# Eight-core transformer block: SyncE waits for x to land before it issues the columns and the later transfers

**Profile.** One profiled execution on the slowest core, in us unless ns is written; L12 is line 12 of the kernel. 1 busy time (PEld: TensorE's weight loads), 2 busy tenths in 40 slices (PEclk: granted clock), 3 DMA queues, 4 the chain that ended last, 5 costly groups with the idle time before them and its releaser, 6 DMA issues.

```text
span 137.7 us, 2459 instructions; the slowest of 8 cores (136.7 to 137.7 us)
## 1 busy us (share of the span) xinstructions
PE 129.9 (94%) x827; PEld 116.2 (84%) x827; DVE 104.7 (76%) x245; ACT 78.3 (57%) x147; POOL 69.3 (50%) x86
## 2 busy tenths in 40 slices
PE   6969999999997999999999999999999999997991
PEld 5759999999885787995988898999898887985990
DVE  2049999776875999399999999798487587765762
ACT  0065989945757499968379675802637046502720
POOL 4003669997459796589907274195923400026000
PEclk9999999999999999999999999999999999999999
DMA  4899999800000969800000000000000000000002
GB/s 112 202 300 273 326 358 309 312 5 7 0 2 19 271 234 361 264 0 0 0 0 5 0 2 0 0 5 0 0 0 0 5 0 0 0 0 2 7 0 76
DMA packets 3037, 11.91 MB, mean 86 GB/s; under 512 B 336, under 2 KB 848, under 8 KB 2384
## 3 DMA queue, kind: packets, MB, share of 16 engines
q1 hardware_dynamic: 3024, 11.74, 27.4%
HBM read 11.48 MB, written 0.26 MB: 85 GB/s over the span
## 4 chain that ended last, share of the span: by engine, by line
PE 84%; DMA 6%; DVE 3%; issue 2%; POOL 2%; ACT 1%; DVEq 0%; SPq 0%; ACTq 0%
PE ps L918 66%; PE ps L909 11%; DMA x<-in_x 6%; PE ps L954 3%; PE ps L996 1%; POOL rstd L495 1%; PE ps L1086 1%; PE ps L933 1%; DVE stats L692 1%; PE ps L1167 1%; DVE x L754 1%; ACT xn L381 0%; ACT xTh L555 0%; POOL vare L489 0%; DVE mv L697 0%
## 5 line engine op out<-in xcount | busy, mean ns | idle before, releaser
L489 POOL TENSOR_SCALAR vare<-mv 128x2 f32<-128x2 f32 (+1 forms) x14 | 3.5, 252 | 32.2 <-DVE mv L697 32.0
L519 POOL TENSOR_TENSOR x<-x,rowc 128x512 f32<-128x512 f32 x10 | 13.8, 1389 | 5.2 <-DVE xn L384 2.8
L595 ACT ACTIVATE hh<-ps,cols 128x512 fp32r<-128x512 f32 x16 | 11.1, 691 | 9.3 <-PE ps L918 8.7
L692 DVE BATCH_NORM_STATS2 stats<-x 128x6 f32<-128x256 f32 x26 | 9.8, 416 | 7.1 <-DMA x<-in_x 6.9
L381 ACT ACTIVATE xn<-x,shift,rstd 128x256 f32<-128x256 f32 x14 | 7.7, 603 | 8.2 <-POOL shift L501 8.2
L334 POOL TENSOR_TENSOR wo_l<-wo_raw,wo_h 128x1024 fp32r<-128x1024 f32 x3 | 7.4, 2480 | 9.4 <-ACT wo_h L532 9.4
L358 DVE TENSOR_TENSOR hl<-ps,hh 128x512 fp32r<-128x512 f32 x16 | 10.5, 684 | 1.0 <-ACT ps L596 0.7
L555 ACT ACTIVATE xTh<-ps 128x512 fp32r<-128x512 f32 (+1 forms) x10 | 5.5, 557 | 10.0 <-PE ps L954 10.0
L596 ACT ACTIVATE ps<-ps,cols 128x512 f32<-128x512 f32 x16 | 10.6, 660 | 0.0
L495 POOL TENSOR_TENSOR rstd<-vare,mhalf 128x2 f32<-128x2 f32 (+1 forms) x14 | 9.8, 701 | 0.6
L933 PE MATMUL ps<-ones 128*128 128x512 f32 x25 | 8.5, 484 | 1.3 <-DVE ones L670 1.3
(11 more groups left out here) (208 smaller groups left out, 426.8 us busy)
## 6 DMA issues: line engine op xcount, KB each, us to landing
wo_raw<-in_wo SPq DMA_DIRECT2D x1, 2048.0 KB, 11.0
x<-in_x SPq DMA_DIRECT2D x1, 1024.0 KB, 7.7
rowc<-in_rows SPq DMA_DIRECT2D x1, 1024.0 KB, 15.9
f1raw<-in_f SPq DMA_DIRECT2D x1, 1024.0 KB, 17.8
f2raw<-in_f SPq DMA_DIRECT2D x1, 1024.0 KB, 19.6
w0a_raw<-in_w0a SPq DMA_DIRECT2D x1, 512.0 KB, 9.5
w0b_raw<-in_w0b SPq DMA_DIRECT2D x1, 512.0 KB, 10.8
w1a_raw<-in_w1a SPq DMA_DIRECT2D x1, 512.0 KB, 12.1
```

The lines of the kernel that those rows point to most:

```text
L519: nc.gpsimd.tensor_tensor(xs, xs, bias.to_broadcast([P, 2, C]), ALU.add).then_inc(biased, 1)
L595: nc.scalar.activation(hh[e][:, f, :], bank, func, bias=bias)
L692: last = nc.vector.bn_stats(stats[:, n % 8, i, :], x[:, t, :])
```

**Timings so far.**

| | us |
|---|---|
| time, median of 3 runs (139.46 to 139.81) | 139.52 |
| time of the profiled execution | 139.47 |
| its span, slowest core (all cores 136.7 to 137.7) | 137.7 |
| granted TensorE clock, all cores | 0.998 to 1.000 |
| busy: PE, DVE, ACT, POOL | 129.9, 104.7, 78.3, 69.3 |

**Reference program.**

```python
x = L0_attn_x                                                   # (2, 1024, 256) f32
x = x + _L0_attn_ref(_layernorm(x), w_qkv, w_proj, b_proj)      # linear attention, 8 heads of 32, relu on q and k
x = x + _L0_ffn_ref(_layernorm(x), Wg, W0a, b0a, W0b, b0b, W1a, b1a, W1b, b1b)   # two experts, top one kept
x = x + _L1_attn_ref(_layernorm(x), Wq, bq, Wk, bk, Wv, bv, Wo, bo)   # softmax over 128 x 128 features, 16 heads
x = x + _L1_ffn_ref(_layernorm(x), w1, b1, w2, b2)              # weights made ternary, gelu
return x

def _L0_attn_ref(x, w_qkv, w_proj, b_proj):
    ...
    q, k = relu(to_heads(q)), relu(to_heads(k))
    vk = jnp.einsum('bhen,bhdn->bhed', v_pad, k)
    out = jnp.einsum('bhed,bhdn->bhen', vk, q)
    out = out[:, :, :-1] / (out[:, :, -1:] + EPS)
    return out @ w_proj.T + b_proj
```

**Modification.** One wait is put into SyncE's program. The issues of wk, x and wq stay where they were; the columns and everything behind them are issued once x has landed, in the order that they had.

```diff
             load("wk", wk)
             sp.dma_start(x[:], x_in).then_inc(x_in_s, 16)
             load("wq", wq)
+            sp.wait_ge(x_in_s, 16)
             sp.dma_start(cols[:], columns[:, P:]).then_inc(cols_in, 16)
             load("wv", wv)
             load("proj", wproj)
```

**Estimate beforehand.** The prediction took the landing of x to bound the kernel where the change acts: 139.5 us less 0.3 us for an earlier x, nothing for the later transfers, gives 139.2 us, with 138.5 to 139.9 us in 8 of 10 cases.

**Effect.** Change in run time: +1.9%.

The changed kernel takes 142.56 us (140.86 to 142.75, 4 runs) against 139.49 us (139.40 to 139.81, 4 runs); the ratio over these runs is 1.0189, with a 95% interval of 1.0108 to 1.027 (the two medians alone give 1.022). The kernel is slower, by 1.1 to 2.7%. The profiled execution is the quickest of the four, 140.86 us with a span of 139.0 us on core 1.

The account below looks back on a forecast made before the run.

Parts of the forecast that it names:

- x bounds the start: At the start TensorE's transposes wait for x's landing, so an earlier x moves the end nearly one for one, 0.9 us at most.
- The wait brings x forward by 0.3 us: In the DMA queue, 0.1 MB fewer later transfers go ahead of x's last bytes: 0 to 0.4 us, taken as 0.3 us.
- The bias row lands at about 15.5 us, in time: Behind the wait, the bproj row's landing goes from 14.0 to about 15.5 us; GpSimd takes it at 15.61 us.
- GpSimd has idle time around the bias, so a late row is taken up: GpSimd takes the bproj row at 15.61 us with idle time before and behind it, so none reaches the chain.
- The strongest way to the other side: Bproj lands over 1.5 us later than thought, GpSimd holds the third pair's norm steps, TensorE waits for keys: about 140.4 us.
- Slower: The whole kernel's time turns out slower than before, beyond the band of within 0.3%; chance 0.13.

**Why the prediction was wrong.**

The prediction was a gain of 0.3 us, to 139.2 us, from an x that lands sooner, with every other transfer late but in time. Measured was a loss of 3.1 us, to 142.56 us. **The main cause is the late landing of one 128 KB transfer, the row of projection biases: 17.6 us instead of 14.2 us (means of the 8 cores). GpSimd's bias step waits for it, and the layer norm steps behind it in GpSimd's list wait too, so that TensorE has to stop for up to 1.8 us near 24 us; where it stood still longest its clock could fall for about 3 us as well.** Making that row late without any wait in SyncE's program lengthened the cores by 1.02 ± 0.36 us; issuing it first behind the wait left no loss (-0.26 ± 0.13 us).

**x bounds the start: right for the slowest core, not for all.** From the start of TensorE's transposes of x to the end of the span, the kernel before took 128.4 to 128.7 us on all eight cores, so an earlier start does move the end one for one. But TensorE waited for x on four cores only, 1.1 us on the slowest (core 7). On the other four its matmuls on the tile of ones lasted until x had landed, and two of these had spans of 137.5 us, against 137.7 us of the slowest. By these spans, an x 0.3 us earlier on every core would have taken about 0.2 us off that execution, an estimate.

**The wait brings x forward by 0.3 us: not seen in x's landings.** The argument was that 0.1 MB of later transfers, moved before x had landed, had delayed it by up to 0.4 us. (Its sum counts wk and x as 1.28 MB; in the unit of the rates they are 1.31 MB, which leaves 0.07 MB and 0.3 us.) Over the traces of four kernels with the wait x landed at 8.51, 8.47, 8.44 and 8.34 us (means of 8 cores each), over four without it at 8.57, 8.43, 8.36 and 8.53 us: 8.44 against 8.47 us, a difference of 0.03 ± 0.17 us. Bytes moved before a landing needn't be bytes that stood in its way. The spans leave a little room: with the bias row issued first behind the wait the cores were 0.26 ± 0.13 us shorter than without the wait, with the row issued ahead of the wait 0.13 ± 0.30 us longer, so a gain of 0.1 to 0.3 us is neither shown nor excluded. The Trainium skill, page "DMA: Bandwidth & Descriptors", section "Two DMAs through the same engine are not ordered", says that within one queue of a DMA engine the descriptors start in order and are pipelined, and that nothing orders work across the 16 engines. By that, an engine that is done with its share of x goes on to the next transfer while a slower one still works on x, and that fits the traces: holding the later transfers back changed x by 0.03 ± 0.17 us. The pages before and after, each of its own slowest core, would have shown a gain of 0.7 us (7.66 against 6.92 us for x); they are different cores, and on the same core it is 6.9 us in both.

**The bias row lands at about 15.5 us, in time: wrong, and this is the step that decided.** The queue was thought to lose the 1 to 2.5 us of its dry spell and then go on at its old rate. It didn't: the row landed at 17.6 us (mean), and the delay grew along the queue, from 0.5 us for the columns over 2.7 us for the weights w0a and 3.4 us for the row to 3.9 us for the weights w1b, where 1 to 2.5 us was forecast for all. Between 9 and 12 us the queue moved 113 to 234 GB/s on the eight cores, where before it moved 268 to 347. On core 7 it moved 135 GB/s there (347 before) and still 246 GB/s between 15 and 18 us (335 before). On core 1 SyncE needed 1.40 and 1.74 us for two of the issues behind the row (w1b and the other rows), where before it needed 0.64 and 0.44 us. Why a queue that has run dry refills so slowly isn't settled by these runs.

**GpSimd has idle time around the bias, so a late row is taken up: too coarse.** Its idle time ahead of the bias was 1.2 us and the room behind it about 1 us. The landing of the row moved by 3.4 us on average and by 4.4 us on core 1 (13.8 to 18.2 us). What is spent of that room can be read core by core: with a landing at 15.9 us TensorE waited 0, at 17.7 us 0.5 to 0.8 us, at 18.2 us 1.8 us. With the two norm steps put ahead of the bias and the row equally late (17.4 us), TensorE's wait was 0.03 us instead of 0.84 us, so the path went through the order of GpSimd's list.

**The strongest way to the other side was named rightly, and given too low a price and a small chance.** "Slower" had 0.13. It was told as a bias row more than 1.5 us later than thought, the norm steps of the third pair held, the keys waiting, 140.4 us. This is what happened; the profiled execution took 140.86 us. The other three took 142.41 to 142.75 us, since in each of them one core showed a mean clock of 0.988 and a span of 140.6 to 140.9 us, while the slowest core at full clock had 138.6 to 138.8 us. So of the 3.1 us, about 1 us is TensorE's wait on a core at full clock, and about 2 us more comes from a core whose clock fell, for which the prediction had no term. Those three executions weren't profiled, so that the clock fell at the wait there is inferred. Two things speak for it. Counting cores with a clock above 0.97 over all executions, 5 of 66 had 0.988 in the changed kernel and in the one where only the row was made late (to 17.5 us), and 1 of 202 in the kernels in which TensorE waits 0.2 us for the keys or not at all. And making the row later still showed the clock fall at this very place: all five cores with a single wait of 1.9 to 2.2 us had 0.988, one with 2.1 us and a second wait 0.976, the two with a wait of 1.4 or 1.6 us 1.000, and on a core at 0.988 the lower level of 1.2 GHz ran from within the wait to 29 us. The Trainium skill, page "TensorE: Matmul & The Clock Gate", section "What's actually happening", describes two levels of that clock, with the lower one as the state that activity lifts. The traces agree: 0.50 behind TensorE's idle time, 0.99 at 29 to 31 us, and values between the two only in windows that hold the change itself.

The rival, that the emptied queue and the later weights cost by themselves, is out: with the pause kept and only the bias row moved to the front, the weights w0a landed at 15.7 to 18.5 us instead of 12.7 to 13.8 us, and the stretch from the start of the transposes to the end stayed at 128.5 to 128.6 us on the cores at full clock.

**What to carry to other kernels.**

When a change delays a whole queue, go through its transfers one by one and compare each landing with its first reader, then with what stands behind that reader in the reader's own list: a small transfer for a step that nobody waits for can hold the next steps, which somebody does. Don't count on an earlier landing from holding back what is queued behind a transfer, and compare a landing over the same cores, since the profile's page shows whichever core was slowest. And price an idle time of TensorE with its clock: on eight cores the time is that of the unluckiest, so a wait that costs 1 us on most cores cost 3 us in the kernel's time.

**What the runs showed of the hardware.**

- TensorE's clock fell in waits of 1.9 to 2.2 us, and not in waits of 1.4 and 1.6 us, on the 8 cores of one execution; in another it didn't fall in a wait of 1.8 us. The mean clock was then 0.988 over the span, on one such core with about 3 us at 1.2 GHz, and beyond the longer wait these cores lost 1.5 to 2.2 us.
- A queue that was drained until x had landed moved 135 GB/s in the next 3 us on core 7 and 246 GB/s six to nine us later, where the undisturbed queue moved 347 and 335 GB/s. A row of 1 KB spread over 128 partitions (128 KB) took 3.6 us or more from its issue to its landing even at the head of the emptied queue, against 1.7 to 2.3 us for the 74 KB of the columns at the same place in the changed kernel.
- The same 128 KB row took about as much of the queue as 0.3 to 0.4 MB of weights, an estimate from these landings: with it between the 512 KB transfers w0a and w0b, w0b landed 2.9 us behind w0a in the kernel before; with it moved further back, 1.9 and 1.6 us.
- The landing of the same 1 MB transfer differs between the cores of one execution by up to 1.6 us (7.9 to 9.5 us), more than any change here moved its mean.
